# A recurrence layer whose exp arguments and first norm move from the vector engine to ScalarE

**Profiler page.** One profiled execution on the slowest core, in us unless ns is written; L12 is line 12 of the kernel. 1 busy time (PEld: TensorE's weight loads), 2 busy tenths in 40 slices (PEclk: granted clock), 3 DMA queues, 4 the chain that ended last, 5 costly groups with the idle time before them and its releaser, 6 DMA issues. The chain is left out here.

```text
span 953.1 us, 17855 instructions
## 1 busy us (share of the span) xinstructions
PE 747.2 (78%) x5888; PEld 532.6 (56%) x5888; DVE 732.6 (77%) x1973; ACT 479.1 (50%) x923; POOL 410.9 (43%) x431
## 2 busy tenths in 40 slices
PE   3487888998837578887577778776589999999993
PEld 1265666666626467776244445454456666666662
DVE  4575888777736988878689999999757887778872
ACT  4243655554533244442244333554477767776771
POOL 7442656554643622322323234332354555455452
PEclk8798999999967799988788877988789999999997
DMA  5414333221040000000000000000000000000003
GB/s 143 91 37 79 69 71 70 57 55 32 6 126 1 0 1 1 0 0 1 1 1 0 0 0 0 0 0 1 0 1 1 1 1 1 0 0 0 1 1 88
DMA packets 31635, 22.41 MB, mean 24 GB/s; under 512 B 6302, under 2 KB 30540, under 8 KB 31564
## 3 DMA queue, kind: packets, MB, share of 16 engines
q1 hardware_dynamic: 31564, 21.50, 10.5%
HBM read 6.41 MB, written 2.10 MB: 9 GB/s over the span
## 5 line engine op out<-in xcount | busy, mean ns | idle before, releaser
L1286 POOL TENSOR_TENSOR re_weighed_low<-re_weighed,re_weighed_high 128x512 fp32r<-128x512 f32 x64 | 86.0, 1343 | 110.5 <-ACT re_weighed_high L1346 108.8
L583 DVE TENSOR_REDUCE at_neg_max<-bank 128x4 f32<-128x512 f32 x128 | 86.1, 686 | 54.4 <-PE bank L454 53.4
L268 POOL TENSOR_SCALAR_AFFINE_SELECT at_probs<-at_probs 128x512 f32<-128x512 f32 x128 | 81.0, 635 | 102.9 <-ACT at_probs L363 101.8
L1479 DVE TENSOR_TENSOR re_weighed<-re_hidden,bank 128x512 f32<-128x512 f32 x120 | 81.5, 684 | 56.6 <-ACT re_hidden L1334 43.6
L363 ACT ACTIVATE at_probs<-bank 128x512 f32<-128x512 f32 x128 | 75.8, 596 | 91.8 <-PE bank L480 91.6
L1334 ACT ACTIVATE re_hidden<-bank,b 128x512 f32<-128x512 f32 x128 | 87.5, 684 | 31.8 <-PE bank L861 30.4
L1346 ACT ACTIVATE re_weighed_high<-re_weighed 128x512 fp32r<-128x512 f32 x120 | 75.4, 628 | 30.2 <-DVE re_weighed L1479 29.3
L1417 PE MATMUL bank<-re_weighed_high,re_high_w 128*128 128x512 f32 x128 | 72.9, 569 | 2.9 <-DVE re_weighed_low L1286 2.4
L859 PE MATMUL bank<-rer_x_high,high_w 128*128 128x512 f32 x128 | 55.1, 430 | 7.9 <-PEq L1716 7.9
L449 PE MATMUL bank<-at_mask,ident_bf 128*128 128x512 bf16 x128 | 51.3, 401 | 12.2 <-DVE at_neg_max L583 8.3
L480 PE MATMUL bank<-at_q_rows,at_k_rows 128*128 128x128 bf16 x512 | 49.7, 222 | 6.5 <-DMA at_q_rows<-at_max_partsT 5.6
(11 more groups left out here) (315 smaller groups left out, 2096.7 us busy)
## 6 DMA issues: line engine op xcount, KB each, us to landing
at_q_rows<-at_q SPq DMA_DIRECT2D x48, 128.0 KB
at_k_rows<-at_k SPq DMA_DIRECT2D x48, 128.0 KB
out<-x_tokens SPq DMA_DIRECT2D x1, 2048.0 KB, 8.7
w<-in_L_ffn_eW SPq DMA_DIRECT2D x2, 960.0 KB
at_q_rows<-at_max_partsT SPq DMA_DIRECT2D x48, 8.0 KB, 2.3
x_tokens<-in_L_attn_x SPq DMA_DIRECT2D x1, 256.0 KB, 2.8
gate<-in_L_ffn_experts_gate SPq DMA_DIRECT2D x1, 256.0 KB, 9.2
up<-in_L_ffn_experts_up SPq DMA_DIRECT2D x1, 256.0 KB, 10.1
```

What stands on the lines that cost most here:

```text
L268: pool.affine_select(out=slot, in_=slot, compare_op=ALU.is_ge, fill=0.0, base=0, pattern=[[0, GROUP], [1, P]], channel_multiplier=-1)\
L583: dve.tensor_reduce(neg_max[:, t, g * GROUP:(g + 1) * GROUP], score_bank[u % 2][:, :].rearrange("p (j k) -> p j k", k=P), AX.X, ALU.max, n ...
L1286: engine.tensor_tensor(weighed_low[:, s, :], source[:, i % HIDDEN, :], weighed_high[:, s, :].bitcast(FP32), ALU.subtract).then_inc(done, 1)
L1479: dve.tensor_tensor(weighed[:, i % HIDDEN, :], hidden[:, i % HIDDEN, :], coef_bank[(p + i) % 2][:, :], ALU.mult).then_inc(weighed_done, 1)
```

**Timings so far.**

- median of 3 runs: 956.75 us (955.86 to 959.07)
- the profiled execution: 954.96 us, span 953.1 us
- busy share of the span: PE 78%, DVE 77%, ACT 50%, POOL 43%
- recurrence layer: about 460 to 690 us of the span
- stretch 592.00 to 619.40 us: DVE 26.55 us busy of 27.40, PE 22.23, ACT 12.21, POOL 10.05; granted TensorE clock 0.89

**Task.**

```python
def step(carry, kv_t):
    aa, bb, pp = carry
    kt, vt = kv_t
    ww = u + kt
    p = jnp.maximum(pp, ww)
    e1 = jnp.exp(pp - p)
    e2 = jnp.exp(ww - p)
    y = (e1 * aa + e2 * vt) / (e1 * bb + e2)
    ww2 = pp + w
    p2 = jnp.maximum(ww2, kt)
    e1b = jnp.exp(ww2 - p2)
    e2b = jnp.exp(kt - p2)
    return ((e1b * aa + e2b * vt, e1b * bb + e2b, p2), y)
...
rwkv = sr * wkv(time_decay, time_first, k, v)
x = x + jnp.einsum('btd,cd->btc', rwkv, Wo)
...
kf = jnp.square(jax.nn.relu(jnp.einsum('btc,fc->btf', xk2, Wk_ffn)))
kv = jnp.einsum('btf,cf->btc', kf, Wv_ffn)
x = x + jax.nn.sigmoid(jnp.einsum('btc,dc->btd', xr2, Wr_ffn)) * kv
```

**Change tried.** The four exp arguments are all written from one difference d = k - top (top shifted by one token): since max(a, b) - a is relu(b - a), the negated arguments are relu(d + exp_decay), relu(-d - exp_decay), relu(d + u) and relu(-d - u). The vector engine now computes only the scan and d; ScalarE computes four Relu activations with scale 1 or -1 and a bias per channel, and the exps with scale -1. The first norm of the layer is applied by ScalarE (`NormOnAct`: Identity with scale and bias) instead of the vector engine. The third and fourth exp move in between the relu and square steps of the feed-forward part. The loops over the middle sequences are written out on all four engines instead of a hardware loop. The semaphore of the sums is split in two, and some semaphores of the attention layer are merged.

```diff
@@ class RwkvFront
-        self.norm = Norm(sb, sem, "norm", minus_half, x_loaded)
+        self.xs_done = sem("xs_done")
+        self.norm = NormOnAct(sb, sem, "norm", minus_half, x_loaded, self.xs_done)
...
-    def apply_x(self, dve, b):
-        self.norm.apply(dve, b, self.tile(self.xs, b), self.tile(self.x, b), self.xs_done)
+    def apply_x(self, act, b):
+        self.norm.apply(act, b, self.tile(self.xs, b), self.tile(self.x, b))
@@ rwkv_layer, gpsimd
-                with pool.Fori(1, SEQS - 3) as b:
+                for b in range(1, SEQS - 3):
@@ rwkv_layer, scalar
+                def distance(b, n):
+
+                    act.wait_ge(diff_done, b + 1)
+                    bias = (exp_decay, decay, w["first"], minus_first)[n]
+                    act.activation(args[:, n, :], diff[:, :], ACT.Relu, scale=(1.0, -1.0)[n % 2], bias=bias[:, :])\
+                       .then_inc(args_done, 1)
+
                 def exponent(b, n):
-                    act.wait_ge(args_done, 5 * b + 2 + n)
-                    act.activation(exps[:, n, :], args[:, n, :], ACT.Exp).then_inc(exps_done, 1)
+                    act.wait_ge(args_done, 4 * b + n + 1)
+                    act.activation(exps[:, n, :], args[:, n, :], ACT.Exp, scale=-1.0).then_inc(exps_done, 1)
...
                 def squares(b, after):
                     for f in range(FCH):
+                        if after >= 1 and f in (1, 2):
+                            exponent(b + 1, f + 1)
...
                 def body(b, start=False, second=False, after=2):
                     if not start:
                         apply_3(b - 1, second)
+                    if after >= 2:
+                        first.apply_x(act, b + 2)
                     if after >= 1:
-                        exponent(b + 1, 0)
+                        distance(b + 1, 0)
+                        distance(b + 1, 1)
                     else:
                         r.normalize(act, 0, first=True)
                     move_x2T(b)
                     if after >= 1:
-                        for n in range(1, 4):
-                            exponent(b + 1, n)
+                        exponent(b + 1, 0)
+                        exponent(b + 1, 1)
+                        distance(b + 1, 2)
+                        distance(b + 1, 3)
...
+                first.apply_x(act, 1)
                 first.scale_xs(act, 1)
                 gate_r(0)
+                act.wait_ge(decay_done, 3)
+                for n in range(4):
+                    distance(0, n)
                 for n in range(4):
                     exponent(0, n)
...
-                with act.Fori(2, SEQS - 2) as b:
+                for b in range(2, SEQS - 2):
@@ rwkv_layer, tensor
-                pe.wait_ge(args_done, 5)
+                pe.wait_ge(diff_done, 1)
...
-                with pe.Fori(0, SEQS - 2) as b:
+                for b in range(0, SEQS - 2):
@@ rwkv_layer, vector
-                def first_args(b):
-                    k, u = k_bank, w["first"][:, :]
+                def scan_top(b):
                     dve.wait_ge(kvr_done, 3 * b + 1)
...
+
+                def subtract_top(b):
                     dve.wait_ge(top_done, b + 1)
-                    dve.scalar_tensor_tensor(out=now_max[:, :], in0=k[:, :], scalar=u, in1=top[:, 0:TOK],
-                                             op0=ALU.add, op1=ALU.max).then_inc(args_done, 1)
-                    dve.scalar_tensor_tensor(out=args[:, 0, :], in0=top[:, 0:TOK], scalar=decay[:, :],
-                                             in1=top[:, 1:1 + TOK], op0=ALU.add, op1=ALU.subtract)\
-                       .then_inc(args_done, 1)
-
-                def last_args(b):
-                    k, u = k_bank, w["first"][:, :]
-                    dve.tensor_tensor(args[:, 1, :], k[:, :], top[:, 1:1 + TOK], ALU.subtract)\
-                       .then_inc(args_done, 1)
-                    dve.wait_ge(args_done, 5 * b + 1)
-                    dve.tensor_tensor(args[:, 2, :], top[:, 0:TOK], now_max[:, :], ALU.subtract)\
-                       .then_inc(args_done, 1)
-                    dve.scalar_tensor_tensor(out=args[:, 3, :], in0=k[:, :], scalar=u, in1=now_max[:, :],
-                                             op0=ALU.add, op1=ALU.subtract).then_inc(args_done, 1)
+                    dve.tensor_tensor(diff[:, :], k_bank[:, :], top[:, 0:TOK], ALU.subtract).then_inc(diff_done, 1)
@@ rwkv_layer, vector, body(b)
-                        first_args(b + 1)
+                        scan_top(b + 1)
                     norm_1.apply(dve, b, lambda t: xhat2[:, t, :], lambda t: x1[:, t, :], xhat2_done)
                     if after >= 1:
-                        last_args(b + 1)
+                        subtract_top(b + 1)
                     mix2(b)
                     if after >= 2:
                         first.second_variance(dve, b + 2)
                     if after >= 1:
                         recurrence(b + 1)
-                    if after >= 2:
-                        first.apply_x(dve, b + 2)
...
-                with dve.Fori(1, SEQS - 3) as b:
+                for b in range(1, SEQS - 3):
```

More of the change, by code:

```diff
@@ L158, in attention_layer @@
         rows_filled = [sem(f"rows_filled{i}") for i in range(AHEAD)]
-        mask_zeroed = sem("mask_zeroed")
-        mask_done = sem("mask_done")
+        mask_filled = sem("mask_filled")
         v_zeroed = sem("v_zeroed")
-        ones_zeroed = sem("ones_zeroed")
         ones_filled = sem("ones_filled")
@@ L184, in attention_layer @@
         weighed = sem("weighed")
-        sums_done = sem("sums_done")
         inverted = sem("inverted")
@@ L290, in _ @@
                 fill_q(pool, 0)
-                pool.memset(mask[:, :], 0.0).then_inc(mask_zeroed, 1)
-                pool.wait_ge(mask_zeroed, 1)
+                pool.memset(mask[:, :], 0.0).then_inc(mask_filled, 1)
+                pool.wait_ge(mask_filled, 1)
                 pool.affine_select(out=mask[:, :], in_=mask[:, :], compare_op=ALU.is_ge, fill=MASKED,
-                                   base=0, pattern=[[-1, P]], channel_multiplier=1).then_inc(mask_done, 1)
+                                   base=0, pattern=[[-1, P]], channel_multiplier=1).then_inc(mask_filled, 1)
                 norm_in.take_power(pool, 0)
@@ L550, in _ @@
                 project_qk(1)
-                pe.wait_ge(mask_done, 1)
+                pe.wait_ge(mask_filled, 2)
                 for u in range(HALF):
@@ L558, in _ @@
                     scores(0, u)
-                pe.wait_ge(ones_filled, 1)
+                pe.wait_ge(ones_filled, 2)
                 for b in range(SEQS):
@@ L569, in fill_ones @@
                     w = v_ones[:, :, :]
-                    dve.memset(w, 0.0).then_inc(ones_zeroed, 1)
-                    dve.wait_ge(ones_zeroed, 1)
+                    dve.memset(w, 0.0).then_inc(ones_filled, 1)
+                    dve.wait_ge(ones_filled, 1)
                     dve.memset(bass.AP(w.tensor, w.offset, [w.ap[0], [STRIP + D, GROUPS], [1, D]]), 1.0)\
@@ L621, in scale_out @@
                         dve.wait_ge(outT_done, n)
-                    dve.tensor_scalar(sums[:, :], o[:, 2 * P:4 * P], 1e-6, None, ALU.add).then_inc(sums_done, 1)
-                    dve.wait_ge(sums_done, n + 1)
+                    dve.tensor_scalar(sums[:, :], o[:, 2 * P:4 * P], 1e-6, None, ALU.add).then_inc(inverted, 1)
+                    dve.wait_ge(inverted, 2 * n + 1)
                     dve.reciprocal(sums[:, :], sums[:, :]).then_inc(inverted, 1)
-                    dve.wait_ge(inverted, n + 1)
+                    dve.wait_ge(inverted, 2 * n + 2)
                     dve.tensor_tensor(outT[:, half_of(half)], o[:, 0:2 * P], sums[:, :], ALU.mult).then_inc(outT_done, 1)
@@ L1012, in body @@
                         if last and i == 2:
+                            next_front.apply_x(act, 0)
                             next_front.scale_xs(act, 0, first=True)
@@ L1151, in body @@
                         if last and i == 1:
-                            next_front.apply_x(dve, 0)
                             next_front.take_moments(dve, 1)
@@ L1570, in __init__ @@
         self.xnT = sb("xnT", [C, 1 + TOK])
-        self.xs_done = sem("xs_done")
         self.var_2_done = sem("var_2_done")
@@ L1586, in second_variance @@
         var_2, rstd, done = self.var_2, self.norm.rstd, self.var_2_done
-        dve.wait_ge(self.norm.rstd_done, b + 1)
+        dve.wait_ge(self.norm.rstd_done, 2 * b + 1)
         dve.tensor_tensor(var_2[:, :], rstd[:, :], rstd[:, :], ALU.mult).then_inc(done, 1)
@@ L1661, in rwkv_layer @@
         denom = sb("denom", [C, 1 + TOK])
-        now_max = sb("now_max", [C, TOK])
+        minus_first = sb("minus_first", [C, 1])
+        diff = sb("diff", [C, TOK])
         args = sb("args", [C, 4, TOK])
@@ L1690, in rwkv_layer @@
         top_done = sem("top_done")
+        diff_done = sem("diff_done")
         args_done = sem("args_done")
@@ L1696, in rwkv_layer @@
```

(38 more changed lines are left out.)

**Effect.** Slower: a run takes 0.53% more time than it did.

| | before | after |
|---|---|---|
| median | 956.88 us (953.82 to 959.07, 8 runs) | 962.15 us (959.68 to 965.91, 8 runs) |
| ratio after / before | | 1.0053, 95% interval 1.0036 to 1.0070 |
| span of the profiled execution | 953.1 us | 959.8 us |

What follows compares the result with a forecast made beforehand. Bound: a ring through gate product, TensorE's projections and ScalarE's in-order list to the vector engine's tail. Per sequence 3.7 us lost against 3.37 regained, +0.3 to +0.7 for six, plus about 2 once: +5, 962 us, range 947 to 976.

Steps and rivals of the forecast that it cites:

- a ring: Middle sequences: gate product, TensorE's projections, ScalarE's tanh, norm tiles, exp, move, feed-forward part, exps, vector engine's tail, next gate product.
- The argument operations: Vector engine: the change takes about three of the five argument operations off it; no time given for them.
- The move comes 2.1 us later: ScalarE ahead of the move: another 1.64 us of norm tiles, and two clipped differences for one exp, delay it about 2.1 us.
- its case for a faster kernel: TensorE's projections at full clock: tanh wait shrinks 2 to 3 us, each sequence saves 1 to 1.5, 949 us; faster 0.30.
- The first relu starts 3.0 us after the move's end, as now: ScalarE's feed-forward part: the first relu keeps its 3.0 us distance from the move's end.
- The loss behind the move: Last exp behind two relu and square pairs ends some 6.6 us after the move, product now starts at 5.0: 1.6 us lost.
- 3.7 had been predicted: Per sequence: total losses of 3.7 us, from the later move (about 2.1) and the late last exp (1.6).
- 3.37 us regained from the norm: Vector engine: the norm application taken from it regains 3.37 us per sequence, set against losses of 3.7.
- Steps on ScalarE: ScalarE: clipped differences at about 0.55 us each, by the three exps in 1.66 us.
- +0.3 to +0.7 us per sequence: Six sequences: net of 3.7 us lost against 3.37 regained, about +0.3 to +0.7 us each.
- About 2 us once, at the start: Start of the layer: four differences ahead of the first sequence's exps cost about 2 us once.
- the sum, +5 us: Whole kernel: +0.3 to +0.7 us for six sequences and about 2 us once, giving +5 us, 962 us.

**Why the prediction of 962 us was right in its sum, and where its steps were wrong.**

**What made the kernel slower.** The third and fourth exp of each sequence were moved in between ScalarE's relu and square steps. There the fourth ends 8.7 us after the end of the move of the transposed second norm. The vector engine could use it 3.8 us earlier, for the product `now_v` (exp times v), and stands idle until then (24.7 us over seven sequences). With these two exps alone put ahead of the second tanh (that of the feed-forward gate), and so ahead of the relu steps, the changed kernel took 945.49 us (ratio to the kernel before 0.9855, 0.9831 to 0.9879) instead of 962.15 (ratio 1.0053): a loss of 0.53% turns into a gain of 1.45%.

**The path through ScalarE's list: right for the kernel after, only nearly so for the kernel before.** The prediction took a ring as the path of both kernels: gate product, TensorE's projections, ScalarE's tanh, the norm's tiles, the move, the feed-forward part. After the change it is the path as far as the move and the exps: the vector engine is busy 42 us less and waits for ScalarE 47.5 us in the layer, where it was 1.4 us. Before the change the vector engine's own list was the path, and the move ended 0.0 to 0.6 us ahead of its reader. In two neighbouring sequences of that kernel the tanh started 8.2 and 5.4 us after the gate product, and yet the vector engine's first step on the moved norm started 7.68 and 7.65 us after `rk_x` (its sum that closes the recurrence part), with no wait.

**The argument operations: miscounted, at no cost to the sum.** The prediction had about three of five taken from the vector engine, and gave them no time. Four are gone, 2.9 us per sequence (five with 3.6 us became one of 0.69). Most of that turned into the 2.26 us that the vector engine now waits for the move, so giving them no time was right.

**"The move comes 2.1 us later": wrong.** ScalarE's additions, 1.64 us of norm tiles and two differences in place of one exp, do what was predicted: the move starts 4.79 us after the tanh instead of 2.55. But the tanh starts 5.38 us after the gate product instead of 8.24, since TensorE's projections end sooner. So the move comes 0.6 us earlier after the gate product (10.17 us instead of 10.79), and 0.15 us earlier after `rk_x`. The prediction had the faster projections only as its case for a faster kernel. The granted clock shows why they were faster. Views by stretch; the columns are the stretch, its length, busy us of PE, PEld, DVE, ACT and POOL (instructions), the granted clock, DMA share, GB/s. Before: the projections, the wait for the move, the gate projection.

```profile
588.60:596.20 7.60, 7.45 (x16) 3.94 (x16) 6.82 (x26) 0.05 (x1) 2.21 (x3) 0.61 0.00 0
596.20:599.50 3.30, 1.10 (x4) 0.56 (x4) 3.30 (x8) 3.30 (x8) 0.00 (x0) 1.00 0.00 0
599.50:602.40 2.90, 2.88 (x19) 2.41 (x20) 2.79 (x7) 2.12 (x4) 0.64 (x1) 1.00 0.00 0
```

After, the same three stages:

```profile
593.30:597.90 4.60, 4.57 (x16) 2.33 (x16) 4.26 (x18) 0.00 (x0) 1.21 (x2) 1.00 0.00 0
597.90:603.50 5.60, 1.12 (x5) 0.55 (x4) 3.35 (x11) 5.54 (x13) 1.01 (x1) 0.82 0.01 1
603.50:608.70 5.20, 5.13 (x19) 4.38 (x20) 4.78 (x8) 2.88 (x6) 1.84 (x1) 0.54 0.00 0
```

The 16 projection matmuls take 4.6 us at the full 2.4 GHz instead of 7.5 us mostly at 1.2 GHz. But the wait for the move, in which TensorE works 1.1 us, has grown from 3.3 to 5.6 us; the clock falls in it, and the gate projection and the first feed-forward matmul behind it take 5.1 us at a granted 0.54 instead of 2.9 us at 1.00. The slow stretch has changed places. The Trainium skill, TensorE: Matmul & The Clock Gate, section "HAM oscillation — how this bites in real kernels", tells of a loop in which TensorE waits for data between bursts of matmuls, so that each burst starts at the low clock. The trace agrees for the wait after the change, with 5.6 us holding 1.1 us of work and then a clock of 0.54; behind the 3.3 us of the kernel before, the clock stayed at 1.00.

**"The first relu starts 3.0 us after the move's end, as now": wrong, by the same clock.** It starts 5.2 us after it. The loss behind the move was put at 1.6 us and is 3.7 (`now_v` starts 8.7 us after the move's end, 5.0 before). The two errors in the position of the move and of the relu have opposite signs and nearly cancel, which is luck: `now_v` starts 3.5 us later, counted from `rk_x` (12.54 to 16.07), where 3.7 had been predicted.

**3.37 us regained from the norm: right.** From `now_v` to the next gate product the vector engine takes 7.59 us instead of 10.87, 3.28 less. With the norm's application put back on the vector engine, the changed kernel took 970.69 us; so having it on ScalarE saves about 8 us, for 1.64 us per sequence there.

**Steps on ScalarE: mis-sized.** A difference (the new clipped argument, relu with a bias per channel) was priced at 0.55 us like an exp. Back to back they start every 0.61 us and last 0.71 us, the exp with no bias 0.61. The Trainium skill, ScalarE: Activation LUTs, section "What ACT_TABLE_LOAD costs", says that each per-partition operand adds about 93 ns; the trace agrees, with 0.10 us between the two.

**"+0.3 to +0.7 us per sequence": right for the moves, but a term was left out.** A middle sequence takes 27.2 us, 0.3 less than before. The change also writes out the hardware loops, and the prediction gave that no time. Done alone in the kernel before, it took a pass from 27.48 to 26.76 us and the kernel to 953.84 us (ratio 0.9943, 0.9924 to 0.9962). Against those 26.76 us the moves cost 0.44 us. Over the six sequences the loops gave 2.9 us (161.30 to 158.41) and the moves took the same 2.9 us back (to 161.29).

**"About 2 us once, at the start": low.** It is 2.9 us. Four differences take 2.45 us behind a tanh for which TensorE's last projection is late, and that projection came 0.7 us later than before. With the differences and exps put ahead of that tanh, the stretch to the first gate product falls from 23.26 to 20.22 us, and the kernel took 959.02 us.

**Left out: the seventh sequence, +1.9 us.** It has no norm to take off the vector engine any more, so the late exp is not set off by anything (24.46 to 26.33 us). With the two exps put ahead it takes 24.14 us.

So the sum, +5 us, put together from 3 in six sequences and 2 at the start, was met by luck: 2.9 at the start, 2.9 from the moves in six sequences and 1.9 in the seventh, less the loops' 2.9. The gain that was left out made up for the losses that were left out or put too low.

**What to carry to other kernels.**

Work moved from a busy engine to one that is half idle is paid for in the second engine's order, not in its share of busy time: read in which place of its list each result is made, what the instruction ahead of it waits for, and how long the reader has been ready. Put what another engine waits for into the gaps where the list waits anyway; two exps of 1.1 us per sequence moved into such a gap were worth 17 us by the medians and 19 us by the ratios (the two traces show 15 us within the layer). And count every part of a change, the form of a loop too, before the sum is believed.

**What the runs showed of the hardware that was not expected.**

A hardware loop over long bodies cost about 0.7 us per pass on this chain (27.48 us, written out 26.76), of which only 0.4 us shows as time without a releaser on the vector engine.

TensorE's slow stretch changed places when work on other engines moved: the projections took 2.9 us less, at a granted clock of 1.00 instead of 0.61, and the gate projection with the first feed-forward matmul 2.2 us more, at 0.54 instead of 1.00. In the kernel before, the slow projections cost a middle sequence nothing: the vector engine waited for no other engine there.
